# One gather chunk in 48 fetched row by row by the sync engine, one by the scalar engine, 46 by GpSimd

### Which function is being tuned?

```
def _L0_gnn_ref(x, edge_src, edge_dst, edge_vals, ...):        # layer 1
    msgs = edge_vals[:, None] * x[edge_src]
    agg = jax.ops.segment_sum(msgs, edge_dst, num_segments=N)
    ...
def _L1_gnn_ref(node_in, edge_attr, edge_len_emb, ..., edge_src, edge_dst):   # layer 2
    src = node_in[edge_src]
    ...
    h = jax.nn.silu(edge_len_emb @ fc_w1 / np.float32(np.sqrt(10.0))) * np.float32(SILU_NORM)
    msg_rad = h @ fc_w2 / np.float32(np.sqrt(64.0))
    messages = msg_ang * msg_rad
    agg = jax.ops.segment_sum(messages, edge_dst, num_segments=node_in.shape[0])
...
h = jnp.maximum(_layernorm(x, axis=-1), 0.0)
x = x + _L0_gnn_ref(h, src, dst, edge_weight, ...)
h = jnp.maximum(_layernorm(x, axis=-1), 0.0)
x = x + _L1_gnn_ref(h, edge_attr_4, edge_attr_10, ..., src, dst)
```

### What does the change do?

A loop body now holds 12 superblocks (48 chunks) instead of 8. The fourth chunk of the last superblock of a body is fetched by the sync engine as 128 DMAs of one row each, that of the one before it by ScalarE, which issues 16 or 12 rows after each of its first ten evictions. The node numbers of these rows are loaded into registers from HBM, up to 32 at a time. TensorE waits for both fetches ahead of the matmuls that use them. The last body of a sweep keeps the gathers of GpSimd for all chunks, so 33 of 34 bodies fetch. ScalarE's last body is taken out of its loop.

```diff
@@ -22,11 +22,14 @@
 J = 4
 SB_EDGES = P * J
 SLOTS = 4
-HALVES = 2
+HALVES = 3
 UNROLL = HALVES * SLOTS
 REAL_SB = -(-E // SB_EDGES)
 STEPS = -(-REAL_SB // UNROLL)
 SB = STEPS * UNROLL
+FETCHED = {UNROLL - 1: 0, UNROLL - 2: 1}
+GROUP = 32
+SHARES = (16, 16) + (12,) * 8
 W = 32
 PAIRS = -(-N // (2 * P))
 NPAD = PAIRS * 2 * P
@@ -91,6 +94,7 @@
         more = part(2 * 2 * D).rearrange("p (b t f) -> p b t f", b=2, t=2)
         self.rows = sb("rows", [P, SLOTS, J, D])
         self.idx = sb("idx", [P, HALVES, SLOTS * J], i32)
+        self.fetched = sb("fetched", [P, len(FETCHED), D])
 
         tiles = self.rows[:, :, :, :].rearrange("p a (c t) f -> p (a c) t f", c=2)
         self.tile_a, self.tile_b = tiles[:, 0:4], tiles[:, 4:8]
@@ -497,6 +501,11 @@
             nc.gpsimd.memset(m.deg, 0.0)
 
 
+def gathers_of(t):
+
+    return 0 if t >= REAL_SB else J - (t % UNROLL in FETCHED and t < SB - UNROLL)
+
+
 def superblocks(nc, eng, m, body, peel_last=False):
 
 
@@ -504,8 +513,11 @@
     rounds = eng.value_load(m.rounds_i[0:1, 0:1], min_val=1, max_val=KROUND)
     with eng.Fori(0, rounds) as r:
         def step(i, u):
-            gathers = len(range(u % SLOTS, REAL_SB, SLOTS))
-            body(r * SB + i * UNROLL + u, i * UNROLL + u, u, r * STEPS + i, r * gathers + HALVES * i + u // SLOTS)
+            mates = range(u % SLOTS, UNROLL, SLOTS)
+            a_round = sum(gathers_of(t) for t in range(u % SLOTS, SB, SLOTS))
+            so_far = sum(gathers_of(v if not at(i, STEPS - 1) else SB - UNROLL + v) for v in mates if v <= u)
+            body(r * SB + i * UNROLL + u, i * UNROLL + u, u, r * STEPS + i,
+                 r * a_round + i * sum(gathers_of(v) for v in mates) + so_far, r * (STEPS - 1) + i, i)
         with eng.Fori(0, STEPS - peel_last) as i:
             for u in range(UNROLL):
                 step(i, u)
@@ -514,7 +526,7 @@
                 step(STEPS - 1, u)
 
 
-def sweep(nc, m, layer, table, idx_rows, emb_rows):
+def sweep(nc, m, layer, table, idx_rows, emb_rows, single_rows):
 
 
     first = layer == 1
@@ -524,6 +536,7 @@
         idx_landed = sems(nc, ctx, *(f"{tag}idx_landed{h}" for h in range(HALVES)))
         emb_landed = sems(nc, ctx, *(f"{tag}emb_landed{h}" for h in range(HALVES)))
         rows_landed = sems(nc, ctx, *(f"{tag}rows_landed{a}" for a in range(SLOTS)))
+        fetch_landed = [sems(nc, ctx, *(f"{tag}fetch_landed{q}_{k}" for k in range(P // GROUP))) for q in range(len(FETCHED))]
         (sel_ready, sums_ready, sums_sb, sumsT_ready, added, hid_ready, hid_sb, rad_ready, rad_sb, chain,
          mask_ready) = sems(nc, ctx, *(tag + n for n in (
              "sel_ready", "sums_ready", "sums_sb", "sumsT_ready", "added", "hid_ready", "hid_sb", "rad_ready",
@@ -538,6 +551,16 @@
         sums_out = [(m.agg_sb0 if first else m.agg_sb)[0:width, b, :] for b in range(2)]
         accs = m.agg3 if first else m.acc
         padding = range(REAL_SB, SB)
+        unfetched = range(SB - UNROLL, SB)
+
+        def fetch(eng, q, i, at0, n):
+
+            _, nodes = nc.values_load_multi_w_load_instructions(
+                single_rows[bass.ds(i * len(FETCHED) + q, 1), at0:at0 + n], engines=[eng.engine], min_val=0, max_val=N - 1,
+                skip_runtime_bounds_check_because="indices of nodes lie below the number of nodes by kind")
+            for p, node in enumerate(nodes):
+                eng.dma_start(m.fetched[at0 + p:at0 + p + 1, q, :], table[bass.ds(node, 1), :]).then_inc(
+                    fetch_landed[q][(at0 + p) // GROUP], 16)
 
         @block.sync
         def _(sp):
@@ -556,10 +579,21 @@
                 sp.sem_inc(mark_s, 1)
                 sp.dma_start(m.idx[:, h, :], idx_rows[bass.ds(half, 1), :, :].rearrange("h p s -> p (h s)")).then_inc(idx_landed[h], 16)
             rounds = sp.value_load(m.rounds_i[0:1, 0:1], min_val=1, max_val=KROUND)
+            def refills(r, i, halves):
+                for h in halves:
+                    refill(r * SB + i * UNROLL + SLOTS * h + SLOTS - 1, HALVES * i + HALVES + h, h)
+
             with sp.Fori(0, rounds) as r:
-                with sp.Fori(0, STEPS) as i:
-                    for h in range(HALVES):
-                        refill(r * SB + i * UNROLL + SLOTS * h + SLOTS - 1, HALVES * i + HALVES + h, h)
+                with sp.Fori(0, STEPS - 1) as i:
+                    sp.wait_ge(sums_ready, r * SB + i * UNROLL + SLOTS)
+                    sp.sem_inc(mark_s, 1)
+                    fetch(sp, 0, i, 0, GROUP)
+                    fetch(sp, 0, i, GROUP, GROUP)
+                    refills(r, i, range(0, 1))
+                    fetch(sp, 0, i, 2 * GROUP, GROUP)
+                    fetch(sp, 0, i, 3 * GROUP, GROUP)
+                    refills(r, i, range(1, HALVES))
+                refills(r, STEPS - 1, range(HALVES))
             rounds = sp.value_load(m.rounds_i[0:1, 0:1], min_val=1, max_val=KROUND)
             for h in range(HALVES):
                 for landed in (idx_landed, emb_landed)[:1 + first]:
@@ -568,7 +602,7 @@
 
         @block.gpsimd
         def _(pool):
-            def step(g, t, u, n, f):
+            def step(g, t, u, n, f, s, i):
                 if at(t, *padding):
                     return
                 h, a = u // SLOTS, u % SLOTS
@@ -577,7 +611,7 @@
                     pool.sem_inc(mark_p, 1)
                 pool.wait_ge(sums_ready, g + 1)
                 pool.sem_inc(mark_p, 1)
-                for j in range(J):
+                for j in range(J if at(t, *unfetched) or u not in FETCHED else J - 1):
                     pool.indirect_dma_start(out=m.rows[:, a, j, :], out_offset=None, in_=table,
                                             in_offset=bass.IndirectOffsetOnAxis(ap=m.idx[:, h, J * a + j:J * a + j + 1], axis=0)
                                             ).then_inc(rows_landed[a], 16)
@@ -602,13 +636,19 @@
                     pe.wait_ge(idx_landed[h], 16 * n + 16)
                     pe.sem_inc(mark_pe, 1)
                 else:
-                    pe.wait_ge(rows_landed[a], 16 * J * (f + 1))
+                    pe.wait_ge(rows_landed[a], 16 * f)
                 pe.wait_ge(sel_ready, g + 1)
                 pe.wait_ge(sums_sb, g + SLOTS - 1)
                 pe.sem_inc(mark_pe, 1)
                 for j in range(J):
+                    rows = m.rows[:, a, j, :]
+                    if j == J - 1 and u in FETCHED and not at(t, *unfetched):
+                        for landed in fetch_landed[FETCHED[u]]:
+                            pe.wait_ge(landed, 16 * GROUP * (s + 1))
+                            pe.sem_inc(mark_pe, 1)
+                        rows = m.fetched[:, FETCHED[u], :]
                     sel = m.sel0[:, b, j, :] if first else m.sel[:, b, j, :, :].rearrange("p c n -> p (c n)")
-                    last = nc.tensor.matmul(sums[b], sel, m.rows[:, a, j, :], start=(j == 0), stop=(j == J - 1))
+                    last = nc.tensor.matmul(sums[b], sel, rows, start=(j == 0), stop=(j == J - 1))
                 last.then_inc(sums_ready, 1)
                 if first:
                     pe.wait_ge(hid_sb, g + SLOTS + 1)
@@ -655,7 +695,9 @@
                 if not first:
                     nc.scalar.activation(sums_out[b][:, D:D + MUL], sums[b][:, MUL:2 * MUL], ACT.Copy)
                 nc.scalar.activation(sums_out[b][:, 0:D], sums[b], ACT.Copy).then_inc(sums_sb, 1)
-            superblocks(nc, act, m, step)
+                if u < len(SHARES) and not at(t, *unfetched):
+                    fetch(act, 1, i, sum(SHARES[:u]), SHARES[u])
+            superblocks(nc, act, m, step, peel_last=True)
 
         @block.vector
         def _(dve):
@@ -1035,15 +1077,15 @@
                 act.wait_ge(out_s[b], 16 * len(range(b, PAIRS, 4)))
 
 
-def build(nc, x, idx_rows, dst_rows, emb_rows, out, **w):
+def build(nc, x, idx_rows, dst_rows, emb_rows, single_rows, out, **w):
     ctx = ExitStack()
     with ctx:
         m = Memory(nc, ctx)
         prepare(nc, m, w, x, idx_rows, dst_rows, emb_rows)
-        sweep(nc, m, 1, m.g_tab, idx_rows, emb_rows)
+        sweep(nc, m, 1, m.g_tab, idx_rows, emb_rows, single_rows)
         second_product(nc, m, w)
         between(nc, m)
-        sweep(nc, m, 2, m.h2_tab, idx_rows, emb_rows)
+        sweep(nc, m, 2, m.h2_tab, idx_rows, emb_rows, single_rows)
         output(nc, m, out)
 
 
@@ -1089,6 +1131,7 @@
     arrays = {
         "x": np.pad(np.asarray(x)[:, FEATURES], ((0, NPAD - N), (0, 0))),
         "idx_rows": halves_again(superblocked(src).reshape(-1, SLOTS, P, J).swapaxes(1, 2).reshape(-1, P, SLOTS * J)),
+        "single_rows": superblocked(src)[:, :, J - 1, 0].reshape(STEPS, UNROLL, P)[:, list(FETCHED)].reshape(-1, P),
         "dst_rows": dst4.reshape(SB, SB_EDGES),
         "dst_slots": by_partition(dst4),
         "emb_rows": halves_again(superblocked(edge_attr_10).transpose(0, 2, 3, 1).reshape(-1, SLOTS, J * EMB, P)
```

### Where does the old version spend its time?

How to read it: one execution, slowest core, us unless ns; L and a number is a source line. 1 busy time by engine, 2 the same in 40 slices (tenths; PEclk the granted TensorE clock), 3 DMA queues, 4 the chain that set the end, 5 groups by cost and what they waited for, 6 DMA issues and landing times. The chain is left out here.

```text
span 4412.7 us, 60377 instructions
## 1 busy us (share of the span) xinstructions
PE 3342.2 (76%) x14986; PEld 2130.1 (48%) x14986; DVE 1179.3 (27%) x3804; ACT 716.1 (16%) x1969; POOL 3143.2 (71%) x3274
## 2 busy tenths in 40 slices
PE   6888888888888888888746666666666666666668
PEld 5454454544444444545424444444444444444447
DVE  6122122212122122212462222222222222222223
ACT  5111111111111111111250000000000000000000
POOL 3777777777777777777237777777777777777771
PEclk9778778778788777877868888888887878788789
DMA  7333333333333333333443333333333333333335
GB/s 242 108 109 110 109 110 109 109 109 109 109 109 109 110 109 110 109 110 109 130 138 104 105 104 105 104 105 104 105 104 105 104 104 105 103 105 105 104 104 146
DMA packets 246354, 496.01 MB, mean 112 GB/s; under 512 B 86095, under 2 KB 137185, under 8 KB 246201
## 3 DMA queue, kind: packets, MB, share of 16 engines
q0 software_dynamic: 154752, 422.78, 32.3%
q1 hardware_dynamic: 84942, 66.54, 5.1%
q10 hardware_dynamic: 6636, 6.40, 0.4%
HBM read 462.83 MB, written 32.67 MB: 112 GB/s over the span
## 5 line engine op out<-in xcount | busy, mean ns | idle before, releaser
L581 POOL DMA_INDIRECT rows<-h_tab,idx x1612 | 1543.8, 958 | 496.7 <-issue 434.6
L581 POOL DMA_INDIRECT rows<-g_tab,idx x1612 | 1529.5, 949 | 493.4 <-issue 422.4
L611 PE MATMUL bank<-rows,sel 128*128 128x256 f32 x3264 | 1105.1, 498 | 409.6 <-DMA rows<-h_tab,idx 402.7
L611 PE MATMUL bank<-rows,big 128*32 128x256 f32 x3264 | 1084.7, 493 | 261.4 <-DMA rows<-g_tab,idx 220.7
L611 PEld LDWEIGHTS bank<-rows,sel 128*128 128x128 f32 x3264 | 776.5, 249 | 628.6 <-issue 493.9
L611 PEld LDWEIGHTS bank<-rows,big 128*32 128x32 f32 x3264 | 409.5, 136 | 753.5 <-issue 605.2
L637 PE MATMUL bank<-ident,agg_sb 128*128 128x128 f32 x1632 | 277.9, 297 | 277.5 <-ACT agg_sb L657 277.5
L637 PEld LDWEIGHTS bank<-ident,agg_sb 128*128 128x128 f32 x1632 | 185.0, 149 | 475.0 <-issue 475.0
L699 DVE TENSOR_TENSOR coef<-big,bank 128x16 f32 x408 | 69.8, 171 | 1250.1 <-PE bank L618 1250.1
L656 ACT ACTIVATE agg_sb<-bank 128x64 f32<-128x64 f32 x408 | 91.0, 223 | 1856.1 <-PE bank L611 1856.1
L710 DVE TENSOR_TENSOR big<-big,bank 128x32 f32 x408 | 76.8, 188 | 1173.1 <-PE bank L637 1173.1
(11 more groups left out here) (99 smaller groups left out, 1419.2 us busy)
## 6 DMA issues: line engine op xcount, KB each, us to landing
rows<-g_tab,idx POOLq DMA_INDIRECT x1612
rows<-h_tab,idx POOLq DMA_INDIRECT x1612, 2.7
big<-in_emb_rows SPq DMA_DIRECT2D x102, 80.0 KB
xh_tab<-rows SPq DMA_DIRECT2D x25, 256.0 KB, 2.2
g_tab<-rows SPq DMA_DIRECT2D x25, 256.0 KB, 2.5
big<-xh_tab SPq DMA_DIRECT2D x5, 1280.0 KB, 13.9
x_tab<-rows SPq DMA_DIRECT2D x25, 256.0 KB, 2.1
h_tab<-rows SPq DMA_DIRECT2D x25, 256.0 KB, 2.2
```

The source lines that it names most:

```text
L581: pool.indirect_dma_start(out=m.rows[:, a, j, :], out_offset=None, in_=table, in_offset=bass.IndirectOffsetOnAxis(ap=m.idx[:, h, J * a + j ...
L611: last = nc.tensor.matmul(sums[b], sel, m.rows[:, a, j, :], start=(j == 0), stop=(j == J - 1))
```

### What were the times without the change?

| | |
|---|---|
| time, median of 3 runs | 4411.48 us |
| profiled execution: time, span | 4414.49 us, 4412.7 us |
| busy share PE / POOL / ACT | 76% / 71% / 16% |
| stretch 180 to 2230 us (sweep of layer 1): PE, POOL, ACT busy | 1750.84, 1482.03, 386.41 us of 2050 |
| stretch 2370 to 4340 us (sweep of layer 2): PE, POOL, ACT busy | 1323.28, 1486.98, 194.81 us of 1970 |
| granted TensorE clock in these two stretches | 0.80, 0.81 |

### Faster or slower?

New time over old: 1.4986, so slower.

The kernel takes 6614.75 us, the median of 4 runs, against 4413.15 us before (4 runs): ratio 1.4986, 95% interval 1.496 to 1.5012. The 66 loop bodies that fetch rows (33 in each sweep) carry the difference: (6614.75 - 4413.15) / 66 = 33.4 us for each.

The account below looks back on a forecast made before the run. GpSimd's gathers were taken to bound both sweeps: 4411 - 166 = 4245 us with 66 fewer per sweep, plus some 45 us given back by ScalarE holding TensorE, made 4290 us, range 4235 to 4700 us.

Parts of the forecast that it names:

- GpSimd's pace with two gathers fewer: Both sweeps: 66 gathers fewer in each remove 166 us if GpSimd stays the pace, ending at 4245 us.
- some 45 us given back: ScalarE holds TensorE back in part of the bodies, returning about a quarter of the gain.
- The pace before: Both sweeps run at GpSimd's pace, 1.255 us per gather in layer 1 and 1.266 us in layer 2.
- the price of a share of rows on ScalarE: Between evictions: 12 x 0.34 = 4.1 us, with SiLU 0.38 and eviction 0.37 makes 4.8 us, the whole superblock.
- The term put at nothing: Loads of node numbers for the fetched rows: no row prices them, so the 4.8 us superblock sum left them out.
- The sync engine was also judged too cheap: Sync engine: 128 x 0.34 = 44 us per 57.7 us body, some 10 us spare for register loads and the end wait.
- The rival that the prediction named for a slower kernel: ScalarE: 0.45 us a row with loads and addresses, 75 us per body, near 5400 us; slower overall given 0.42.

### Why was the prediction wrong?

The forecast was 4290 us, between 4235 and 4700 us: GpSimd's pace with two gathers fewer, and some 45 us given back because ScalarE would now and then hold TensorE up. The kernel took 6614.75 us.

**The pace before was read rightly.** GpSimd's gathers, 1.255 to 1.266 us each, set the time of both sweeps, and taking 2 of 48 from it is worth 66 x (1.255 + 1.266) = 166 us. With one transfer for each share of rows, and so neither loads nor single-row issues, the kernel took 4248.05 us, against 4245 us worked out for GpSimd's pace alone.

**The step that failed is the price of a share of rows on ScalarE.** The prediction took 0.34 us per row from the smallest issue shown before, put the loads of node numbers at nothing because no row priced them, and so let 12 rows with the SiLU and the eviction fit into the 4.8 us of a superblock (512 edges, a twelfth of a loop body). In the changed kernel a row takes 0.387 us, which is 12 x 0.047 = 0.6 us more a superblock, and each share of rows needs 2.7 us of loads first: 1.07 us for a pointer, which is loaded again each time, and 1.52 us for the numbers. A superblock with 12 rows takes 7.6 us, with 16 rows 10 us. The term put at nothing was the larger one by far.

**The main cause of the loss is ScalarE's instruction stream.** It handles loads and issues in order, so the next SiLU and eviction stand behind them, TensorE waits for both, and GpSimd waits for TensorE's slots: ScalarE's SiLU waited 2504.9 of its 2592.4 us idle on ScalarE's own stream. With ScalarE's fetch alone the kernel took 6563.04 us, with both fetches 6614.75 us, without either 4413.15 us. With ScalarE alone fetching, but the loads and most of the address arithmetic taken out of the loop (and the same 16 rows fetched again and again), it took 4419.49 us. So the row issues alone, at 0.31 us, hardly cost anything, and what was taken out of the loop makes up 6563 - 4419 = 2144 us. How it divides between loads and arithmetic no run shows; by their durations it is mostly the loads, 2.7 us a share against 12 x (0.387 - 0.31) = 0.9 us. Nor does any run have the loads without the row issues; as an estimate from the rows, 2.7 us of loads, one issue of 0.31 us and 0.75 us of SiLU and eviction would fit into 4.8 us.

In a body of layer 1 the ten superblocks that issue rows take 78.7 us (1078.68 to 1157.41 us of the timeline), against 50.4 us in that run without loads, and the two that issue none 18.1 us against 11.0 us. Of these last 7 us some 3 us are the load ahead of the next body's first issue; the rest is not settled, and the lower clock of TensorE may have a part in it.

**The sync engine was also judged too cheap, and it was hidden behind ScalarE.** The prediction gave it 44 us of a 57.7 us body. With its fetch alone a body took 80.2 us and the kernel 5700.89 us: four loads of 4.8 us, rows at about 0.42 us, and 8.5 us from the end of a body to the first row of the next. Without loads in the loop the same fetch ran at GpSimd's pace, 4331.59 us.

**The rival that the prediction named for a slower kernel was right in kind and too small.** It named loads and address arithmetic on ScalarE as what would turn the gain round, at 0.45 us a row in all, 75 us a body and 5400 us. Measured was (2.7 + 4.6) / 12 = 0.61 us a row and 60.5 + 33.4 = 93.9 us a body.

**Two prices that pages give.** The Trainium skill, "Runtime: NRT & Kernel Launch", section "Instruction fetch mechanics", puts a register load at about 200 ns per register even in bulk. As an estimate by that page of the Trainium skill, 12 numbers would take 2.4 us. The trace has 1.52 us for them, and (3596 - 1516) / (32 - 12) = 104 ns for each further number (the sync engine's 32 against ScalarE's 12), so the measurement decides; by the page's figure the forecast would still have been a slower kernel. The Trainium skill, "DMA: Bandwidth & Descriptors", section "Issuing engines are not separate DMA queues", calls the time to start a DMA usually small relative to the DMA itself. For single rows of 1 KB it is not small here: a row's issue took 0.387 us, and TensorE could use the last row 1.3 us after its issue. The transfers overlap each other and the issues on one engine do not, so 12 rows kept ScalarE for 4.64 us.

### What carries over to other kernels?

Before work is moved to an engine that looks idle, price everything its instruction stream must do in order, register loads and address arithmetic included, and compare it with the slot between two tasks that others wait for; a low busy share (16% for ScalarE here) says nothing of that. If a term has no row to price it, the range has to hold the case in which it decides. A gather by GpSimd at 1.26 us for 128 rows is cheap beside 128 single issues at 0.387 us, 50 us of another engine's time, before any load.

### What was not expected?

- Loading numbers into registers from HBM inside a loop costs a pointer load of 1.07 us each time, besides 1.34 to 2.43 us for 12 or 16 numbers and 3.34 to 3.96 us for 32.
- Two streams of single-row transfers delay each other although each alone does not. Without loads, the last rows were usable 1.35 us after their issue with ScalarE alone and 5.9 us with both engines in the bodies shown, and the kernel took 4419.49 and 4830.99 us. The delay outlasts the other stream: the sync engine had issued its last row 7.7 us before ScalarE issued its own. What they queue on was not tried. Both of these kernels fetch the same 16 rows again and again, so a part of repeated addresses in it isn't ruled out either.
- A load whose registers nothing uses was not in the program that ran: with one transfer for each share, the trace holds none of the 660 loads of ScalarE. A run made to price a term has to be searched for that term before its time is read.
